# Small matmuls widened to 128 columns, and the expert stages' weights prepared one stage ahead

### Which function is being tuned?

```python
mod = silu(c) @ wmod                       # 6 x 256 per sequence and layer
h = (x - m) / sqrt(v + eps) * (1 + scale) + shift
q = q / norm(q) * qk_temp; k = k / norm(k) # second layer
logits = xt @ gate_w; top 2 of softmax     # 4096 tokens, 8 experts
# each expert takes at most 640 tokens of each rank:
y = gelu(buf @ w1 + b1) @ w2 + b2 + gelu(buf @ wd) @ wu
out += tok * keep * w
out += 0.2 * (gelu(xt @ sw1 + sb1) @ sw2 + sb2 + gelu(xt @ swd) @ swu)
```

### Which lines change?

Modulation, variances, head sums and gate keep their stationary operands, and their moving operand becomes 120 or 128 columns, by repeating the same columns with a stride of zero (the variances use all columns of a constant matrix); only the first copy of the result is read. The modulation waits for each layer's weights by itself. The shared expert's weights are loaded and halved in the row stage; the first expert's weights are loaded during the shared stage, and halved there on ScalarE before its last two batches and on GpSimd behind the scatter of the rows. Their buffers lie where the token rows were, so ScalarE waits for the whole scatter.

```diff
+def repeated(x, times):
+    rows, n = x.shape
+    return x.rearrange("p (o n) -> p o n", o=1).broadcast_to([rows, times, n])
...
-                pe.wait_ge(s_wmod, 32)
                 for l in range(2):
+                    pe.wait_ge(s_wmod[l], 16)
...
-                            mm = pe.matmul(ps_mod[:, l, m, :], wmod[:, l, c, m * P:(m + 1) * P],
-                                           cond_silu[:, l, c, :], start=(c == 0), stop=(c == DT - 1))
+                            mm = pe.matmul(ps_mod[:, l, m, :].rearrange("p (r b) -> p r b", b=B),
+                                           wmod[:, l, c, m * P:(m + 1) * P],
+                                           repeated(cond_silu[:, l, c, :], P // B), start=(c == 0), stop=(c == DT - 1))
...
-                mm = pe.matmul(self.ps_var[:, q:q + 1], self.sq[b % self.deep][:, c, q * P:(q + 1) * P], self.k.mean_of[:, 0:1],
+                mm = pe.matmul(self.ps_var[:, q, :], self.sq[b % self.deep][:, c, q * P:(q + 1) * P], self.k.mean_of[:, :],
...
-                        mm = pe.matmul(ps_s[:, q, :], sq[t][0:r, q * P:(q + 1) * P], by_head[t][0:r, :],
+                        mm = pe.matmul(ps_s[:, q, 0:P // HEADS * HEADS].rearrange("p (r n) -> p r n", n=HEADS),
+                                       sq[t][0:r, q * P:(q + 1) * P], repeated(by_head[t][0:r, :], P // HEADS),
...
-                            mm = pe.matmul(ps_l[:, q, :], h[:, c, tile], gate_w[:, c, :], start=(c == 0), stop=(c == DT - 1))
+                            mm = pe.matmul(ps_l[:, q, :].rearrange("p (r n) -> p r n", n=E), h[:, c, tile],
+                                           repeated(gate_w[:, c, :], P // E), start=(c == 0), stop=(c == DT - 1))
...
 # row stage: SyncE, GpSimd, ScalarE
+                for dst, name in ((w1, "sw1"), (w2, "sw2")) + small:
+                    sp.dma_start(dst.ap(), ins[name]).then_inc(s_w, 16)
...
+                    pool.wait_ge(s_high, n + 1)
+                    pool.tensor_tensor(dst[1][:, :, :], src, dst[0][:, :, :].bitcast(FP32), ALU.subtract).then_inc(s_low, 1)
...
+                    if b in (1, 2, 3):
+                        dst, src = ((w1_2, w1[:, :, :]), (w2_2, w2[:, :, :]), (h2, h[:, :, batch(0)]))[b - 1]
+                        act.copy(dst[0][:, :, :], src).then_inc(s_high, 1)
...
 # shared stage: SyncE, GpSimd, ScalarE
+                for w, name in enumerate(("w1", "w2")):
+                    wait(sp, s_raw_low, 2 * w)
+                    sp.dma_start(raw[:, :], ins["exp_" + name][0:1].rearrange("o p a n -> p (o a n)")).then_inc(s_raw, 16)
...
                 pool.wait_ge(s_send, 16 * TOP * TT)
...
+                for w in range(2):
+                    for q in range(2):
+                        pool.wait_ge(s_raw_high, 2 * w + q + 1)
+                        pool.tensor_tensor(piece(w, q, 1), raw_part(q), piece(w, q, 0).bitcast(FP32), ALU.subtract).then_inc(s_raw_low, 1)
...
-                split_h(0, 0)
-                act.wait_ge(s_w, 16 * 6)
-                for w, w_2 in ((w1, w1_2), (w2, w2_2)):
-                    act.copy(w_2[0][:, :, :], w[:, :, :]).then_inc(s_w_high, 1)
...
+                act.wait_ge(s_send, 16 * TOP * TT)
...
                 for u in range(2):
+                    act.wait_ge(s_raw, 16 * (u + 1))
+                    for q in range(2):
+                        act.copy(piece(u, q, 0), raw_part(q)).then_inc(s_raw_high, 1)
                     one(B - 2 + u, u, u == 1)
...
 # expert stage
                 for u in range(2):
-                    load_weights(u, u)
                     load_rows(u, u)
+                load_weights(1, 1)
...
-                high_small(0)
-                for piece in range(CHUNKS):
-                    high(0, piece)
+                act.sem_inc(s_small_high, SMALL)
+                act.sem_inc(s_w_high, CHUNKS)
```

More of the change, by code:

```diff
@@ L138, in phase_modulation @@
         mag = sb("mod_mag", [P, 2, DT, B])
-        ps_mod = ps("mod_ps", [P, 2, 6 * DT, B])
-        s_cond, s_wmod, s_const = k.sem("mod_cond_in"), k.sem("mod_wmod_in"), k.sem("mod_const_in")
+        ps_mod = ps("mod_ps", [P, 2, 6 * DT, P])
+        s_cond, s_const = k.sem("mod_cond_in"), k.sem("mod_const_in")
+        s_wmod = [k.sem(f"mod_wmod_in{l}") for l in range(2)]
         s_x, s_silu, s_mm = k.sem("x_in"), k.sem("mod_silu"), k.sem("mod_product")
@@ L147, in _ @@
                 for l in range(2):
-                    sp.dma_start(wmod[:, l, :, :], ins["wmod"][:, l, :, :]).then_inc(s_wmod, 16)
+                    sp.dma_start(wmod[:, l, :, :], ins["wmod"][:, l, :, :]).then_inc(s_wmod[l], 16)
                 sp.dma_start(k.ident[:, :], ins["ident"]).then_inc(s_const, 16)
@@ L185, in _ @@
                 dve.wait_ge(s_mm, 1)
-                link(dve.tensor_copy(k.mod[:, :, :, :], ps_mod[:, :, :, :]))
+                link(dve.tensor_copy(k.mod[:, :, :, :], ps_mod[:, :, :, 0:B]))
                 for chunk in (CA, CB):
@@ L275, in __init__ @@
         self.k, self.l, self.shift, self.scale, self.out, self.ones, self.deep = k, layer, shift, scale, out, ones, deep
-        self.ps_wide, self.ps_var = ps(name + "_ps_wide", [P, S]), ps(name + "_ps_var", [P, QT])
+        self.ps_wide, self.ps_var = ps(name + "_ps_wide", [P, S]), ps(name + "_ps_var", [P, QT, P])
         self.ps_mean = ps(name + "_ps_mean", [P, S]) if deep > 1 else self.ps_wide
@@ L318, in act_std @@
         wait(act, self.s_rstd, b)
-        act.activation(self.std[:, :], self.ps_var[:, :], ACT.Sqrt,
+        act.activation(self.std[:, :], self.ps_var[:, :, 0], ACT.Sqrt,
                        bias=self.k.eps[:, 0:1]).then_inc(self.s_std, 1)
@@ L395, in phase_project @@
             scale = [sb(pre + f"unit_scale{t}", [P, QT, rows[t]]) for t in range(ROT)]
-            ps_s, ps_n = ps(pre + "ps_s", [P, QT, HEADS]), ps(pre + "ps_n", [P, S])
+            ps_s, ps_n = ps(pre + "ps_s", [P, QT, P]), ps(pre + "ps_n", [P, S])
             s_sq, s_sum, s_len, s_clip, s_inv = (k.sem(pre + n) for n in ("sq", "sum", "len", "clip", "inv"))
@@ L622, in root @@
                     wait(act, s_clip, b)
-                    act.activation(length[:, :, :], ps_s[:, :, :], ACT.Sqrt).then_inc(s_len, 1)
+                    act.activation(length[:, :, :], ps_s[:, :, 0:HEADS], ACT.Sqrt).then_inc(s_len, 1)
                 def v_columns(b):
@@ L1576, in _, with phase_rows @@
                     one(B - 2 + u, u, u == 1)
-def phase_rows(k, ins, h, h_rows, logits):
+def phase_rows(k, ins, h, h_rows, logits, shared):
     nc = k.nc
@@ L1587, in phase_rows @@
         norm = TokenNorm(k, "row_ln", sb, ps, 1, SB, CB, lambda b, c: h[:, c, batch(b)], ones, 2)
-        ps_l = ps("row_ps_l", [P, QT, E])
+        ps_l = ps("row_ps_l", [P, QT, P])
         ps_r = [ps(f"row_ps_r{w}", [P, QT, D]) for w in range(2)]
         zero = sb("row_zero", [P, BLOCK // P * D])
+        w1, w2 = sb("shr_w1", [P, DT, FF]), sb("shr_w2", [P, FT, D])
+        (w1_2, w2_2, h2), small = shared
+        s_w, s_high, s_low = (k.sem("row_" + n) for n in ("shared_in", "shared_high", "shared_low"))
         s_gate, s_ones, s_lg, s_rows, s_kept, s_logits = (k.sem("row_" + n) for n in (
@@ L1608, in _ @@
                 pool.memset(zero[:, :], 0.0).then_inc(s_zero, 1)
+                for n, (dst, src) in enumerate(((w1_2, w1[:, :, :]), (w2_2, w2[:, :, :]), (h2, h[:, :, batch(0)]))):
+                    pool.wait_ge(s_high, n + 1)
+                    pool.tensor_tensor(dst[1][:, :, :], src, dst[0][:, :, :].bitcast(FP32), ALU.subtract).then_inc(s_low, 1)
             @block.tensor
@@ L1656, in _ @@
                     act.copy(h_rows[:, QT * b:QT * (b + 1), :], ps_r[b % 2][:, :, :]).then_inc(s_kept, 1)
+                    if b == 1:
+                        act.wait_ge(s_w, 16 * (2 + len(small)))
+                    if b in (1, 2, 3):
+                        dst, src = ((w1_2, w1[:, :, :]), (w2_2, w2[:, :, :]), (h2, h[:, :, batch(0)]))[b - 1]
+                        act.copy(dst[0][:, :, :], src).then_inc(s_high, 1)
                     if b + 2 < B:
@@ L1673, in _ @@
                     dve.wait_ge(s_lg, b + 1)
-                    dve.tensor_copy(logits[:, QT * b:QT * (b + 1), :], ps_l[:, :, :]).then_inc(s_logits, 1)
+                    dve.tensor_copy(logits[:, QT * b:QT * (b + 1), :], ps_l[:, :, 0:E]).then_inc(s_logits, 1)
                     if b + 2 < B:
@@ L1678, in _, with phase_shared @@
                         norm.dve_centre(dve, b + 3)
-def phase_shared(k, ins, h, h_rows, logits, weight, slot_to, slot_from):
+def phase_shared(k, ins, h, h_rows, logits, weight, slot_to, slot_from, shared, expert):
     nc = k.nc
@@ L1686, in phase_shared @@
         sb, ps = alloc(nc, phase)
-        w1, w2 = sb("shr_w1", [P, DT, FF]), sb("shr_w2", [P, FT, D])
-        b1, b2 = sb("shr_b1", [P, FT]), sb("shr_b2", [P, DT])
-        wd, wu = sb("shr_wd", [P, DT, RANK]), sb("shr_wu", [RANK, D])
+        (w1_2, w2_2, h_first), small = shared
+        b1, b2, wd, wu = (dst for dst, name in small)
```

(102 more changed lines are left out.)

### What did one profiled run look like?

The page is one execution under the profiler, slowest core; times in us unless marked ns, Lnnn a source line. Parts: engine busy times, 40 slices in busy tenths (PEclk is TensorE's granted clock), DMA queues, the critical chain, the costliest instruction groups (busy, mean ns, idle before and its releaser), DMA issues. The chain is left out here.

```text
span 2708.0 us, 43742 instructions
## 1 busy us (share of the span) xinstructions
PE 2310.3 (85%) x16000; PEld 1491.2 (55%) x16000; DVE 1663.4 (61%) x2622; ACT 1205.3 (45%) x1731; POOL 865.4 (32%) x1226
## 2 busy tenths in 40 slices
PE   6758888888887799998995997878996999999952
PEld 4421221222121477775563765566775999999951
DVE  2768999999996533333763664553333666666634
ACT  1325888888887043442332333034542333333310
POOL 0441111111110022221443111006703666666556
PEclk9777999999999899999875999889997999999985
DMA  4452222222221200000233443430202222222124
GB/s 162 146 178 83 72 68 66 72 68 68 70 68 55 78 1 0 0 0 23 92 104 109 134 133 113 146 118 10 101 14 92 76 77 76 77 76 76 40 64 150
DMA packets 164917, 213.66 MB, mean 79 GB/s; under 512 B 24784, under 2 KB 123760, under 8 KB 161648
## 3 DMA queue, kind: packets, MB, share of 16 engines
q1 hardware_dynamic: 158576, 194.21, 22.1%
q0 software_dynamic: 6144, 16.79, 2.0%
HBM read 110.14 MB, written 99.61 MB: 77 GB/s over the span
## 5 line engine op out<-in xcount | busy, mean ns | idle before, releaser
L993 DVE TENSOR_REDUCE att_top<-att_ps_m 128x1 f32<-128x512 f32 x1024 | 635.6, 684 | 30.6 <-PE att_ps_m L903 29.5
L979 ACT ACTIVATE att_prob<-att_ps_s 128x1024 f32<-128x1024 f32 x512 | 502.9, 1024 | 94.1 <-PE att_ps_s L921 94.1
L903 PE MATMUL att_ps_m<-att_kx,att_qx 56*128 56x512 bf16 x1024 | 331.3, 393 | 87.4 <-DVE att_top L993 73.6
L921 PE MATMUL att_ps_s<-att_qx,att_kx 59*128 59x512 bf16 x1024 | 319.4, 387 | 2.1 <-ACT att_prob L979 1.8
L903 PEld LDWEIGHTS att_ps_m<-att_kx,att_qx 56*128 56x128 bf16 x1024 | 81.4, 93 | 421.8 <-DVE att_top L993 349.7
L2157 POOL TENSOR_TENSOR exp_hid_low<-exp_hid,exp_hid_high 128x256 fp32r<-128x256 f32 x320 | 245.5, 791 | 208.4 <-DVE exp_hid_high L2190 208.4
L933 PE MATMUL att_ps_o<-att_prob,att_v 128*32 128x512 f32 x2048 | 273.6, 606 | 0.8 <-ACT att_prob L979 0.5
L2190 DVE CAST exp_hid_high<-exp_hid 128x256 fp32r<-128x256 f32 x320 | 132.1, 424 | 135.5 <-ACT exp_hid L2120 133.8
L124 PE MATMUL exp_ps_h<-exp_x_low,exp_w_high 128*128 128x256 f32 x640 | 193.7, 303 | 2.8 <-POOL exp_w_low L2146 2.8
L2120 ACT ACTIVATE exp_hid<-exp_ps_h,exp_b 128x256 f32<-128x256 f32 x320 | 152.2, 476 | 87.7 <-PE exp_ps_h L126 80.2
L837 POOL TENSOR_TENSOR att_neg<-att_zero,att_top 128x16 f32<-128x16 f32 x64 | 14.2, 221 | 543.4 <-DVE att_top L993 543.4
(11 more groups left out here) (282 smaller groups left out, 5282.9 us busy)
## 6 DMA issues: line engine op xcount, KB each, us to landing
o_rows<-att_o SPq DMA_DIRECT2D x96, 256.0 KB, 2.2
exp_w<-in_exp_w SPq DMA_DIRECT2D x16, 1024.0 KB
att_qx<-q_parts SPq DMA_DIRECT2D x128, 112.0 KB
q_parts<-prj_parts SPq DMA_DIRECT2D x16, 768.0 KB, 3.6
att_qx<-q_parts SPq DMA_DIRECT2D x32, 384.0 KB
expert_rows<-row_zero SPq DMA_DIRECT2D x42, 256.0 KB, 3.0
exp_rows<-expert_rows SPq DMA_DIRECT2D x42, 256.0 KB
expert_out<-exp_y SPq DMA_DIRECT2D x40, 256.0 KB
```

The lines of the kernel that those rows point to most:

```text
L903: pe.matmul(bank(step)[:, :], qx[u][lo:lo + DOT, jj, q * P:(q + 1) * P], kx[u][lo:lo + DOT, :], start=True, stop=True).then_inc(s_unit, 1)
L921: mm = pe.matmul(ps_s[half][:, j % HALF, :], kx[u][lo:lo + FULL, kt * P:(kt + 1) * P], qx[u][lo:lo + FULL, j // TILES, :], start=True, sto ...
L979: act.activation(prob[:, kt % 2, HALF * half:HALF * (half + 1), :], ps_s[half][:, :, :], ACT.Exp, scale=SCALE).then_inc(s_prob, 1)
L993: dve.tensor_reduce(top[n % 2][:, col:col + 1], bank(("top", UNITS * n + m))[:, :], AX.X, ALU.max).then_inc(s_top, 1)
```

### What were the times without the change?

| what | value |
|---|---|
| time, median of 3 runs | 2711.55 us (2708.44 to 2714.93) |
| profiled execution | 2709.85 us, span 2708.0 us |
| busy: TensorE, VectorE, ScalarE, GpSimd | 2310.3, 1663.4, 1205.3, 865.4 us |
| mean granted TensorE clock | 0.921 of full speed |
| modulation, first to last matmul | 11.58 to 32.20 us |
| first projection, TensorE | 36.22 to 191.24 us |
| second projection, TensorE | 1257.83 to 1449.47 us |
| variances of a batch (16 matmul instructions) | 1.84 to 3.58 us |
| row stage, last matmul ends | 1813.43 us |
| shared stage, first product | 1834.93 us |
| expert stage, first load and first large product | 2052.28 and 2074.42 us |

### What was expected?

TensorE was taken as the engine the others wait for, losing time to its low clock and idle stage heads. Gains of 9 + 8 + 13 + 4 + 16 + 13 - 3 = 60 us gave 2651 us, between 2630 and 2676.

### Faster or slower?

Faster: a run takes 2.6% less time than it did.

The changed kernel takes 2639.23 us, the median of 4 runs (2635.41 to 2643.77), against 2710.61 us before in the same comparison: a ratio of 0.9735 with a 95% interval of 0.9716 to 0.9755. The profiled execution took 2635.41 us, its span is 2633.6 us. The forecast was 2651 us.

A forecast was written before the change was run, and what follows sets the result against it.

The forecast's parts named there:

- Modulation: Modulation: starting after the first layer's weights, at 130 ns a matmul once warm, it ends some 9 us earlier.
- First projection: First projection: wider matmuls keep TensorE's clock high; 8 us counted, as idling 3.17 us before every variance may drop it.
- Second projection: Second projection: wider matmuls keep TensorE's clock high, with gaps under 1 us; 13 us gained in all.
- Gate and row stage: Gate stage: wider matmuls that keep TensorE's clock high give 4 us.
- Stage heads: Weights prepared ahead: shared stage's idle start of 21.50 us gives 16 us, expert stage's 22.1 us start gives 13 us.
- Casts in the shared stage: Shared stage: casts that ScalarE now does before the last two batches cost about 3 us.
- The stall that was named as the way to a slower kernel: Shared stage: ScalarE's scatter wait and casts cost more than both starts give, clock low: 2725 us; chance of slower 0.03.

### Why was the prediction right in sum and wrong in its terms?

The forecast was 2651 us between 2630 and 2676; 2639.23 us were measured. The main cause is that TensorE runs less at its low clock and waits less at the heads of two stages. Widening the small matmuls alone gives 2669.4 us, 1.5% under the kernel before. Preparing the weights one stage ahead on top of it gives another 30 us: it takes 39 us from two stage heads and loses about 7 of them in the row stage. Without the widening it gives only 2705.4 us, because the row stage, to which the halving moved, then took 104.6 us instead of 68.9 in the traced execution, at a granted clock of 0.55. With only that stage's matmuls wide, preparing the weights gives 2674.4 us; with all matmuls narrow and GpSimd's subtractions in that stage cut into pieces it gives 2675.4 us. What kept the clock down in the one case is thus not settled.

**Modulation: right but for its end.** It was to end some 9 us earlier by an earlier start and a higher clock, and then be held by the load of x. The first projection starts 11.2 us earlier, by a start 3.86 us sooner and 13.32 instead of 20.62 us of matmuls. The load of x did not hold it: the DMA engines moved 0 GB/s from 20 to 24 us, and from the last matmul to the next stage's first it is 4.0 us in both kernels.

**First projection: right mechanism, half the size.** I counted 8 us because TensorE's idle time of about 3 us before every variance might drop the clock again. It gave 17.6 us, 151.2 instead of 168.8. From variance to variance a batch took 17.5 us before (106.36 to 123.82) and 14.3 us after, where the clock held (88.83 to 103.09); where it fell behind the same idle time, 15.9 us (72.91 to 88.83). That happened in 2 batches only, and even those gain: the clock was low for 3.5 us (0.52 from 74.0 to 77.5 us), and before the change for 7 us (0.51 from 107 to 114 us). In both it fell during the variances and not in the idle time ahead of them.

**Second projection: wrong.** The step was that here, with short gaps, the clock's gain becomes time, 13 us; the stage gained 4.6 us. TensorE did speed up: between its first and last matmul there it was busy for 149.9 us instead of 164.6, at a granted clock of 0.88 instead of 0.78. But two thirds of that became waiting. Before the variances it waits 2.24 us for ScalarE's squares, where it waited 0.6 to 0.9 us before, and in a batch of 19.5 us at full clock VectorE is busy for 16.1 us and TensorE for 16.5. I had read busy TensorE and short gaps as "TensorE sets the pace" without following the other engines' work in the same batch. With three VectorE multiplications a batch left out, 1.9 us, such a batch took 18.5 us, and the wait for the squares stayed at 2.23 us. So VectorE's work is a part of the chain that sets the pace. Another part is ScalarE's order: the squares stand behind a cast that waits 1.59 us for GpSimd. What that order costs was not measured.

**Gate and row stage: wrong.** 4 us were to be gained, and nothing was. The clock's part was there: with the widening alone the stage takes 62.7 instead of 68.9 us. What I left out was that GpSimd's subtractions, moved into this stage, hold VectorE up. A product of 0.69 us took 4.72 us behind each of the two large ones, which left TensorE idle for 2.74 and 2.28 us. With the subtractions in pieces of 256 columns the product takes 0.94 us and the stage 62.5 us. The Trainium skill says so in "SBUF — State Buffer", section "Who interferes with whom": a VectorE instruction with two SBUF inputs and a GpSimd instruction that reads SBUF exclude each other for a whole instruction. The trace agrees, with 4.72 us against 0.69 us, and the pieces bear out that it is the instruction and not the work.

**Stage heads: right, the second too small.** The shared stage's start gave 18.3 us where 16 were counted. From the last shared product to the combination it is 20.9 us less where 13 were counted. Of these, 14.3 us lie before the first large expert product. There the halving of the rows had also been slow: VectorE's cast and subtraction took 1.59 and 2.71 us while GpSimd subtracted the weights, and take 0.43 and 0.69 us now that it does not. The other 6.6 us lie in the blocks behind it.

**Casts in the shared stage: too much counted.** 3 us were set down, 0.4 us were lost (213.8 against 213.4 us): 1.3 us behind the routing's matmuls, where the casts lie (184.4 against 183.1 us), less 0.9 us at the stage's start, where the clock was higher (0.95 against 0.89). The stall that was named as the way to a slower kernel did not come: the scatter had ended before ScalarE asked for it, and ScalarE still waits for TensorE, 3.46 us, after the first weight's casts.

**What the sum did not hold.** It treated the two halves as independent. They aren't: the gains of each alone are 41 and 5 us by these medians (2710.6 less 2669.4 and 2705.4; 9 us by the second run's own ratio of 0.9967), and together 71 us. That the total fell within the range is in part luck, misses that cancel: about 17 us too little in the first projection and the expert stage's start, 13 us too much in the second projection and the row stage.

### What carries over to other kernels?

Before work is moved into a stage that was dense, add up what each engine does there per iteration, and look for GpSimd operations that will run beside VectorE's: cut them into pieces no longer than the wait that the stage can bear. Where narrow matmuls take as long as ones of 128 columns, try the wide form and read the granted clock of the products behind them; the gain ends where the other engines' chain per iteration is as long. When a change has two halves, run each alone: if the gains do not add up to the whole, one half changes what the other meets.

### What did the runs show of the hardware?

A dense stage can stay at the lower clock. In the row stage with narrow matmuls TensorE was busy for 97% of the time (101.65 of 104.60 us); the clock fell in the first gate and stayed at 0.50 for the 90 us that were left, the lower of its levels of 1.2 and 2.4 GHz. The same 368 matmul instructions took 68.9 us at 0.85 in the run with GpSimd's subtractions cut into pieces, and with 128 columns and no weights prepared there 62.7 us at 0.97. So a busy TensorE alone did not bring the clock back in that stage. The Trainium skill, "TensorE: Matmul & The Clock Gate", section "What's actually happening", has it that the throttled state is the default and that activity releases it. The trace with that stage's matmuls wide and the weights prepared agrees in that the clock came back while TensorE worked on without a wait (variances of 3.09 us, then a product of 1.88 us); the one with narrow matmuls does not, for 90 us.

128 columns cost next to nothing against one: the variances of a batch took 1.84 us with one column and 1.95 us with 128, both at the high clock in the row stage.

The expert products whose moving operand is read from the buffer of the first expert's kept halves, which every second expert uses, took less than those with the other buffer. The groups of the profile after:

```profile
L130 PE MATMUL exp_ps_y<-exp_w_low,exp_hid_high 128*128 128x256 f32 x320 | 90.7, 283 | 0.0
L130 PE MATMUL exp_ps_y<-exp_kept,exp_hid_high 128*128 128x256 f32 x320 | 88.6, 277 | 0.0
```

6 ns over three such groups of 320 are 5.8 us, about the 6.6 us that the blocks behind the first product gained. What differs is where the buffers lie in SBUF; that this is the cause is not shown.
